# A new TensorE order in the tile loop of a graph attention kernel

## The diff under test

TensorE's order within a tile was c0 and c1 of the scores, the added adjacency, the difference and even scores, the singles with c2, the weighted sum. It becomes the added adjacency, the weighted sum, the difference with the singles, c2 with the even scores, then c0 and c1 of the tile that follows. The singles and c2 trade halves of the array's rows. There are 422 pairs instead of 512, so 510 singles instead of 330; 120 columns get their adjacency by matmul instead of 160, and GpSimd multiplies 722 columns instead of 682. The weighted sum follows five tiles behind instead of four; VectorE takes the singles' maximum before the pairs', and ScalarE copies a head's sums one step earlier, behind the exponential.

```diff
-PAIRS = 512
+PAIRS = 422
...
-ADDED = 160
+ADDED = 120
...
-LAG = 4
+LAG = 5
...
+        def tile_behind(h, i):
+
+            g = (h - 1) * TILES + i + 1
+            return (1 + g // TILES, g % TILES) if g < HEADS * TILES else None
...
-                    if i == (LAG if h < HEADS else LAST_LAG):
-                        copy_sums(h - 1)
                     act.wait_ge(shifted_ready, parts_before(h) + 2 * i + 1)
                     nc.scalar.activation(probs[i][A, 0:EDGES[2]], pair_ps[A, 0:EDGES[2]], ACT.Exp, scale=SCALE).then_inc(exp_done, 1)
+                    if i == (LAG if h < HEADS else LAST_LAG) - 1:
+                        copy_sums(h - 1)
...
+                    if ahead:
+                        single_maximum(*ahead)
                     if pairs:
                         pair_maximum(*pairs)
                         if pairs[1] == TILES - 1:
                             join_parts(pairs[0])
-                    if ahead:
-                        single_maximum(*ahead)
-                    else:
+                    if not ahead:
                         side_product(h, i)
...
-                mm(single_ps, max_queries(h, s, GROUPS[0]), k_ops[h % 3][0:MAX_ROWS, 2 * PAIRS:N], start=True, stop=True).then_inc(singles_ready, 1)
+                g = GROUPS[1]
+                mm(single_ps, max_queries(h, s, g), k_ops[h % 3][g:g + MAX_ROWS, 2 * PAIRS:N], start=True, stop=True).then_inc(singles_ready, 1)
...
-                rows = slice(GROUPS[c > 0], GROUPS[c > 0] + SCORE_ROWS)
+                rows = slice(GROUPS[c == 1], GROUPS[c == 1] + SCORE_ROWS)
...
-                    if h > 1 or i:
-                        shifted_third(h, i, 0)
-                        shifted_third(h, i, 1)
+                    add_adjacency(h, i)
+                    for tile in sums_beside(h, i):
+                        weighted_sum(*tile)
+                    if h == 1 and 1 <= i <= len(EXTRA_TILES):
+                        extra_sum(i - 1)
                     if ahead:
                         diff_scores(*ahead)
+                        single_scores(*ahead)
+                    shifted_third(h, i, 2)
                     if pairs:
                         even_scores(*pairs)
-                    if ahead:
-                        single_scores(*ahead)
-                    shifted_third(h, i, 2)
-                    for tile in sums_beside(h, i):
-                        weighted_sum(*tile)
-                    if h == 1 and 1 <= i < LAG:
-                        extra_sum(i - 1)
+                    following = tile_behind(h, i)
+                    if following:
+                        shifted_third(*following, 0)
+                        shifted_third(*following, 1)
```

More of the change, by code:

```diff
@@ L1225, in shifted_third, with add_adjacency @@
                 bank = third_ps[(h * TILES + t) % 2] if c == 2 else t_ps[:, c, :]
-                rows = slice(GROUPS[c > 0], GROUPS[c > 0] + SCORE_ROWS)
+                rows = slice(GROUPS[c == 1], GROUPS[c == 1] + SCORE_ROWS)
                 ins = mm(bank[:, 0:w], k_ops[h % 3][rows, t::TILES], q_ops[h % 3][rows, c0:c0 + w], start=True, stop=c != 1)
[L1228 to L1236, removed]
-                    ins.then_inc(shifted_ready, 1)
+                if c == 2:
+                    ins.then_inc(shifted_ready, 1)
+            def add_adjacency(h, t):
+                if h == 1:
+                    pe.wait_ge(ident_half_set, 1)
+                    pe.wait_ge(adj_split, t + 1)
+                c0, w = EXP_COLS[1]
+                for part in range(2):
+                    ins = mm(t_ps[:, 1, ADDED_AT - c0:w], ident_half[0:ROWS, :], adj_halves[0:ROWS, t, part * ADDED:(part + 1) * ADDED],
+                             start=False, stop=part == 1)
+                ins.then_inc(shifted_ready, 1)
             def weighted_sum(h, t):
```

## The program it belongs to

```python
h = jnp.maximum(_layernorm(x, axis=-1), 0.0)
x = x + _L0_gnn_ref(h, adj, L0_gnn_weight, L0_gnn_bias)
h = jnp.maximum(_layernorm(x, axis=-1), 0.0)
x = x + _L1_gnn_ref(h, adj, adj, ...)
...
# _L1_gnn_ref(x, spatial_encoding, edge_encoding, ...), d = 128, n = 1354, 8 numbers per head
a = jnp.einsum('dnh,dmh->dnm', q, k) * scale
a = a + spatial_encoding + edge_encoding
a = jax.nn.softmax(a, axis=2)
out = jnp.einsum('dnm,dmh->dnh', a, v)
```

## Where the time went without the edit

| of the profiled execution | |
|---|---|
| its time | 436.72 us |
| span of the slowest core | 434.8 us (cores 432.1 to 434.8) |
| PE busy (TensorE matmul) | 412.8 us, 95% |
| ACT busy (ScalarE) | 376.9 us, 87% |
| DVE busy (VectorE) | 373.3 us, 86% |
| POOL busy (GpSimd) | 335.2 us, 77% |
| mean granted TensorE clock, by core | 0.96 to 0.97 |

### One profiled run, no edit

The page is one execution under the profiler, slowest core; times in us unless marked ns, Lnnn a source line. Parts: engine busy times, 40 slices in busy tenths (PEclk is TensorE's granted clock), DMA queues, the critical chain, the costliest instruction groups (busy, mean ns, idle before and its releaser), DMA issues.

```text
span 434.8 us, 9491 instructions; the slowest of 8 cores (432.1 to 434.8 us)
## 1 busy us (share of the span) xinstructions
PE 412.8 (95%) x3165; PEld 150.1 (35%) x3165; DVE 373.3 (86%) x1102; ACT 376.9 (87%) x627; POOL 335.2 (77%) x281
## 2 busy tenths in 40 slices
PE   6979987699999999999999999999999999999995
PEld 3655822233332333333233323333333233333343
DVE  4897798779999999999999999999989899997873
ACT  2746897579999999999999999999999999997751
POOL 5031588769888988898889888888989898887760
PEclk9999996579999999999999999999999999999998
DMA  6997338100101101010101010101010101001100
GB/s 175 285 338 280 72 89 178 47 6 11 38 20 25 29 18 36 13 35 11 38 12 37 9 38 12 35 11 42 7 44 2 45 10 38 1 10 40 34 2 8
DMA packets 25159, 23.75 MB, mean 55 GB/s; under 512 B 18681, under 2 KB 21795, under 8 KB 24600
## 3 DMA queue, kind: packets, MB, share of 16 engines
q1 hardware_dynamic: 25112, 23.16, 19.8%
HBM read 19.55 MB, written 3.51 MB: 53 GB/s over the span
## 4 chain that ended last, share of the span: by engine, by line
PE 81%; DVE 7%; SPq 5%; DMA 3%; ACT 2%; issue 1%; DVEq 0%; ACTq 0%
PE o_ps L1250 27%; PE t_ps L1227 14%; PE s_ps L1195 13%; PE t_ps L1234 12%; PE s_ps L1203 5%; PE s_ps L1227 2%; PE s_ps L1111 2%; SPq L424 2%; SPq L385 1%; DMA x_rows<-in_x 1%; PE s_ps L1144 1%; DVE o_rows L1021 1%; PE s_ps L1212 1%; PE t_ps L1296 1%; ACT ring L747 1%
## 5 line engine op out<-in xcount | busy, mean ns | idle before, releaser
L564 POOL TENSOR_TENSOR ring<-ring,adj_sb 124x682 f32<-124x682 f32 (+1 forms) x176 | 286.6, 1629 | 50.0 <-ACT ring L747 47.8
L747 ACT ACTIVATE ring<-t_ps 124x842 f32<-124x842 f32 x176 | 154.2, 876 | 16.8 <-PE t_ps L1234 12.1
L1250 PE MATMUL o_ps<-ring,v_sb 124*9 124x339 f32 (+4 forms) x1408 | 133.3, 450 | 0.9 <-DVE ring L1009 0.8
L988 DVE CUSTOM_DVE_ANT_0 diff<-s_ps,diff 128x512 f32<-128x512 f32 x171 | 117.2, 686 | 2.4 <-issue 2.4
L1227 PE MATMUL t_ps<-q_ops,k_ops 64*128 64x512 f16 (+1 forms) x440 | 109.9, 390 | 0.4 <-ACT ring L747 0.2
L687 ACT ACTIVATE diff<-s_ps 128x512 f32<-128x512 f32 x171 | 102.5, 599 | 4.2 <-PE s_ps L1195 3.2
L978 DVE TENSOR_REDUCE part_max<-s_ps 128x1 f32<-128x330 f32 x171 | 84.7, 495 | 0.9 <-PE s_ps L1203 0.8
L1212 PE MATMUL s_ps<-k_ops,q_ops 63*128 63x512 f16 x171 | 76.9, 450 | 0.9 <-DVE part_max L988 0.5
L1195 PE MATMUL s_ps<-pair_ops,q_ops 63*128 63x512 f16 x171 | 74.8, 437 | 1.0 <-ACT diff L687 1.0
L1009 DVE TENSOR_TENSOR ring<-s_ps,adj_sb 124x512 f32<-124x512 f32 x88 | 60.8, 691 | 13.4 <-ACT s_ps L752 12.4
L1009 DVE TENSOR_TENSOR ring<-t_ps,adj_sb 124x512 f32<-124x512 f32 x88 | 60.7, 689 | 12.7 <-ACT t_ps L752 11.6
(11 more groups left out here) (210 smaller groups left out, 350.2 us busy)
## 6 DMA issues: line engine op xcount, KB each, us to landing
adj_sb<-in_adj_t SPq DMA_DIRECT2D x2, 2708.0 KB, 23.9
k_ops<-k_split SPq DMA_DIRECT2D x68, 42.3 KB, 1.9
q_ops<-q_split SPq DMA_DIRECT2D x32, 84.6 KB, 2.4
adj_sb<-in_adj_t SPq DMA_DIRECT2D x1, 2031.0 KB, 33.6
ring<-in_wqk SPq DMA_DIRECT2D x1, 1024.0 KB, 11.4
ring<-in_adj_mine SPq DMA_DIRECT2D x1, 1001.0 KB, 11.2
v_sb<-v_rows SPq DMA_DIRECT2D x17, 47.6 KB
o_cols<-o_sb SPq DMA_DIRECT2D x45, 11.9 KB
```

What stands on the lines that cost most here:

```text
L564: tt(probs[t][A, cols], probs[t][A, cols], adj[A, t, cols], ALU.mult).then_inc(pool_probs, 1)
L747: nc.scalar.activation(probs[i][A, 0:EDGES[2]], pair_ps[A, 0:EDGES[2]], ACT.Exp, scale=SCALE).then_inc(exp_done, 1)
L988: nc.vector.tensor_tensor_reduce(out=d, in0=max_ps(m)[0][1], in1=d, scale=1.0, scalar=LOWEST, op0=ALU.add, op1=ALU.max, accum_out=part_max ...
L1250: ins = mm(o_ps[32 * c:32 * c + VROW, at:at + w], v_sb[b][0:ROWS, t * VROW:(t + 1) * VROW], probs[t][0:ROWS, c0:c0 + w], start=t == 0, sto ...
```

## Forecast, written ahead of the run

TensorE bounded the loop before; VectorE was to bound it after, at 1.84 us a tile with a little waiting: 436.8 - 9.8 (163 x 0.06) + 1.5 for maxima ahead of the loop = 428.5 us, range 421 to 435.

## Measured

Run time went down by 3.7%.

The kernel takes 420.43 us, the median of 4 runs (420.09 to 421.58), against 436.84 us before: a ratio of 0.9631 with a 95% interval of 0.9615 to 0.9647. It is faster, by 16.4 us.

A forecast was written before the change was run, and what follows sets the result against it.

The forecast's parts named there:

- TensorE is the bound, and that a shape change costs about 0.11 us: Tile loop: TensorE, busy 40.00 of 40 us, bounds it before the change; each array shape change costs about 0.11 us.
- the columns bring 0.04 us: Added adjacency matmuls in each tile: losing 80 of 320 columns saves TensorE about 0.04 us.
- TensorE's need was put at 1.75 us: Tile loop after the change: TensorE alone would need 1.90 - 0.15 = 1.75 us a tile.
- VectorE becomes the bound at 1.83 us a tile: Tile loop after the change: VectorE's 1.73 us share grows by 0.095 to 1.83 us and becomes the bound.
- GpSimd and ScalarE would need 1.77 and 1.78 us: Tile loop: GpSimd's 1.67 us grow to 1.77; ScalarE's 1.87 us lose 90 columns, falling to an estimated 1.78.
- a tile would take 1.84 us, 163 tiles, and 1.5 us more ahead of the loop: Loop: 0.06 us less in each tile, 9.8 us altogether; ahead of it, 16 longer VectorE maxima cost up to 1.5 us.
- The way to the other side: Loop: VectorE's idle 0.165 us stays atop 1.83, making 1.995 us a tile; kernel near 452 us; slower given 0.13.

## Afterwards

### Why the prediction was right in direction and too small

The forecast was 428.5 us, between 421 and 435; the kernel takes 420.4 us.

The main cause of the 16.4 us: TensorE bounded the loop, busy for 40.00 of 40 us, and its time for a tile without waiting fell from 1.90 to 1.70 us. About half of that is the fewer columns (the new sizes in the old order: 1.81 us a tile and 428.6 us for the kernel), the other half the shape change that is gone (with the weighted sum moved so that four shape changes remain, and all else as after the change but for one copy a head that comes a tile later: 1.81 us a tile and 427.6 us, against 420.4).

**That TensorE is the bound, and that a shape change costs about 0.11 us.** Right. The price was worked out from the spacing of starts before (0.36 us for a pass up to the next shape, 0.25 for a further pass in one run), and put to the test it measured 1.81 - 1.70 = 0.11 us. The Trainium skill's page "TensorEngine Tiling (Array Packing)", section "Key Properties", says that a change of tiling mode drains TensorE while a change of tile does not; the spacing of these starts agrees, with 0.11 us for a mode change beside passes on both halves of the rows that follow each other without such a gap.

**That the columns bring 0.04 us.** Too small. Only the 80 columns of the added adjacency were counted; they measured 0.03 us. The pass of the difference and even scores also lost 90 columns, which the forecast left out: the run that it stands in measured 0.06 us less, and the old order with the new sizes took 1.81 us a tile, 0.09 less. So TensorE's need was put at 1.75 us and measured 1.70.

**That VectorE becomes the bound at 1.83 us a tile.** This is the step that failed, and it made the forecast gain half of the measured one. The forecast took VectorE's busy share, 0.91 of a 1.90 us tile, as the time that it needs, and added 0.095 us. The addition was good; the base was not. VectorE's timeline of the kernel before has one tile, behind the joining of the maxima, in which it catches up and waits for nothing:

```profile
206.01 0.18 DVE L997 TENSOR_REDUCE neg_max<-part_max 128x11 f16<-128x22 f32 x1
...
226.83 0.18 DVE L997 TENSOR_REDUCE neg_max<-part_max 128x11 f16<-128x22 f32 x1
226.93 0.49 DVE L978 TENSOR_REDUCE part_max<-s_ps 128x1 f32<-128x330 f32 x1
227.34 0.69 DVE L1009 TENSOR_TENSOR ring<-t_ps,adj_sb 124x512 f32<-124x512 f32 x1
227.95 0.68 DVE L988 CUSTOM_DVE_ANT_0 diff<-s_ps,diff 128x512 f32<-128x512 f32 x1
...
228.56 0.49 DVE L978 TENSOR_REDUCE part_max<-s_ps 128x1 f32<-128x330 f32 x1
```

From the singles at 226.93 to those at 228.56 it takes 1.63 us, not 1.73. An operation's record is up to 0.08 us longer than the distance to the next start when the next is ready (0.49 against 227.34 - 226.93 = 0.41, and 0.69 against 227.95 - 227.34 = 0.61). An engine that waits between operations shows that tail as busy time, and one that doesn't hides it: VectorE's busy 1.73 us before the change stand for 1.63 us of need. After the change, in a stretch where it runs on without a wait, VectorE takes 243.98 - 242.26 = 1.72 us a tile:

```profile
242.26 0.68 DVE L1014 TENSOR_TENSOR ring<-t_ps,adj_sb 124x512 f32<-124x512 f32 x1
242.86 0.68 DVE L983 TENSOR_REDUCE part_max<-s_ps 128x1 f32<-128x510 f32 x1
...
243.98 0.68 DVE L1014 TENSOR_TENSOR ring<-s_ps,adj_sb 124x512 f32<-124x512 f32 x1
```

That is 1.63 + 0.09, the forecast's own addition on the right base. For a head, 11 x 1.72 and 0.27 for the joining of the maxima (240.27 to 240.54 us in the same timeline) make 19.2 us, where 19.72 pass. In the kernel with the shorter weighted sum VectorE does run on like this, at 19.24 us a head. After the change it has gaps, as between its product at 249.16 us and the singles' maximum at 249.99: 0.83 us from start to start where 0.60 is the distance without a wait.

**That GpSimd and ScalarE would need 1.77 and 1.78 us.** GpSimd is full but does not bound the loop: with 40 of 722 columns left out of its product the kernel took 420.2 us. For ScalarE the same error as for VectorE: in a tile without a wait it takes 1.69 us (its exponentials at 250.88 and 252.57).

**That a tile would take 1.84 us, 163 tiles, and 1.5 us more ahead of the loop.** It takes 1.79 us, because what bounds the loop after the change is none of the engines alone but a ring of two: ScalarE's relu waits for the difference scores behind the weighted sum, then its next exponential is late, and TensorE waits for that exponential before it may fill the bank again. Once around this ring takes 3.54 us, and two tiles go by in it, one of 1.85 and one of 1.69 us. With 100 of 339 columns of the weighted sum left out in most tiles, the wait was gone and the kernel took 413.0 us; there a head takes 19.24 us, VectorE's own need. The relu and the added matmuls, which the new sizes shorten, lie in that ring too: with the old sizes the new order alone alternates between 1.92 and 1.76 us, and saves only 5.9 us though TensorE would do 1.75.

The 1.5 us for VectorE's extra maxima ahead of the loop do not show. The loop's first exponential starts at 84.67 us before; with the new sizes in the old order, which has the same extra work, at 84.62, and in the new order at 85.91 with the old sizes and 85.73 with the new ones. What there is of a later start comes with the order, and why is not shown. With 1.79 us a tile and the rest of the forecast as it stood, the sum would have been 436.8 - 163 x 0.11 + 1.5 = 420.4 us; that it meets the measured time so closely, with a term of 1.5 us that does not show, is luck.

**The way to the other side**, VectorE's waits for ScalarE staying on top of its work and 1.995 us a tile, did not happen: on the page, VectorE's idle time before its product, nearly all of it ended by ScalarE, falls from 13.4 + 12.7 to 1.9 + 1.6 us. That it had come from TensorE's pace fits this but was not tested. The 452 us of that way also left the 1.5 us out: 436.8 + 163 x 0.095 + 1.5 = 453.8.

A head takes 19.72 us, 0.25 more than 11 x 1.77 = 19.47. By the trace they lie in the tile in which ScalarE also copies a head's sums: it takes 2.00 us from one exponential to the next in each of the 11 heads between 120 and 345 us, and the other tiles take 1.77 in the mean. What stays open is how much of this the loop would get back without the copy there; no run leaves it out.

### What to carry to other kernels

To find who bounds a loop next, price each engine by the distance of its starts in a stretch where it waits for nothing, not by its busy share: a busy share of an engine that waits contains tails that vanish when it is pressed. Four engines at 97% do not say which one limits; look for tiles that alternate, and follow the wait around. Where matmuls of several array shapes share a loop, put those of one shape in one run, and check with each move what the engine that reads their results was waiting for.

### What was not expected of the hardware

The overlap of records: in the kernel after, VectorE's 0.68 us operations start 0.60 us apart; ScalarE's relu of 0.52 us is followed after 0.42, its exponential of part 2 of 0.59 us after 0.51, and that of parts 0 and 1 of 0.86 us after 0.76. The Trainium skill's page "ScalarE: Activation LUTs", section "What ACT_TABLE_LOAD costs", states that back-to-back activations overlap by about 93 ns; the trace agrees, with 0.08 to 0.10 us.
